# A state-space layer with a mixture of experts on eight cores: the chain of twelve sums moved from GpSimd's tensor operations to adding transfers

**Profile.** One profiled execution on the slowest core, in us unless ns is written; L12 is line 12 of the kernel. 1 busy time (PEld: TensorE's weight loads), 2 busy tenths in 40 slices (PEclk: granted clock), 3 DMA queues, 4 the chain that ended last, 5 costly groups with the idle time before them and its releaser, 6 DMA issues.

```text
span 152.7 us, 2793 instructions; the slowest of 8 cores (151.8 to 152.7 us)
## 1 busy us (share of the span) xinstructions
PE 140.0 (92%) x936; PEld 118.4 (78%) x936; DVE 108.3 (71%) x194; ACT 100.7 (66%) x195; POOL 94.0 (62%) x90
## 2 busy tenths in 40 slices
PE   7797879879989989999999999999999999999970
PEld 5575648445547969899999986889899999999960
DVE  1476899999997795799988984630676556666731
ACT  4777999999999969883574571136456556465410
POOL 4400459999999999999999999924432003031001
PEclk9999999999999999999999999999999999999998
DMA  5693767825685513547400000000000000000011
GB/s 134 182 288 103 119 154 224 254 57 155 205 113 147 173 38 122 159 131 180 99 0 2 6 0 0 0 0 4 0 0 4 0 0 0 0 4 0 0 37 34
DMA packets 11506, 11.94 MB, mean 78 GB/s; under 512 B 1213, under 2 KB 7397, under 8 KB 11493
## 3 DMA queue, kind: packets, MB, share of 16 engines
q1 hardware_dynamic: 11205, 11.68, 29.1%
q10 hardware_dynamic: 288, 0.09, 0.3%
HBM read 11.45 MB, written 0.33 MB: 77 GB/s over the span
## 4 chain that ended last, share of the span: by engine, by line
PE 53%; DMA 15%; POOL 12%; DVE 9%; issue 6%; ACT 1%; POOLq 1%; SPq 1%; DVEq 0%
DMA b_rep<-bc_dram 12%; PE ps_f L520 7%; PE ps_d L477 6%; PE ps_d L481 6%; PE ps_d L478 6%; POOL slots L1133 6%; PE ps_c L481 3%; PE ps_c L477 3%; PE ps_c L478 3%; PE ps_f L518 3%; PE ps_f L517 3%; PE ps_f L516 3%; PE ps_y L440 2%; DVE xn L879 2%; POOL rstd L1117 2%
## 5 line engine op out<-in xcount | busy, mean ns | idle before, releaser
L1133 POOL TENSOR_TENSOR slots<-u,b_rep 128x512 f32<-128x512 f32 x31 | 39.0, 1275 | 11.5 <-DVE b_rep L944 9.0
L951 DVE TENSOR_TENSOR_SCAN slots<-ps_d,slots 128x512 f32<-128x512 f32 (+1 forms) x33 | 38.4, 1180 | 1.4 <-POOL slots L1133 0.9
L1164 POOL TENSOR_TENSOR wd_lo<-w_down,wd_hi 128x512 fp32r<-128x512 f32 x8 | 10.8, 1360 | 24.0 <-ACT wd_hi L746 24.0
L477 PE MATMUL ps_d<-x_hi,w_lo 128*128 128x256 f32 x84 | 24.8, 296 | 0.0
L752 ACT ACTIVATE sg<-ps_d 128x512 f32<-128x512 f32 x21 | 12.5, 596 | 18.3 <-PE ps_d L481 18.3
L481 PE MATMUL ps_d<-x_lo,w_hi 128*128 128x256 f32 x84 | 23.4, 279 | 0.0
L478 PE MATMUL ps_d<-x_hi,w_hi 128*128 128x256 f32 x84 | 23.4, 278 | 0.0
L1011 DVE TENSOR_TENSOR hm<-sg,ps_d 128x512 f32<-128x512 f32 x21 | 14.3, 680 | 8.8 <-PE ps_d L481 7.2
L1158 POOL TENSOR_TENSOR w_lo<-w_stage,w_hi 128x1024 fp32r<-128x1024 f32 x8 | 19.0, 2375 | 0.0
L427 PE MATMUL ps_y<-slots,ident 128*128 128x512 f32 x30 | 15.2, 606 | 1.8 <-DVE slots L960 1.8
L477 PEld LDWEIGHTS ps_d<-x_hi,w_lo 128*128 128x128 f32 x84 | 15.8, 188 | 0.4 <-issue 0.3
(11 more groups left out here) (175 smaller groups left out, 335.4 us busy)
## 6 DMA issues: line engine op xcount, KB each, us to landing
b_rep<-bc_dram SPq DMA_DIRECT2D x14, 256.0 KB, 6.0
w_stage<-wg SPq DMA_DIRECT2D x8, 256.0 KB, 3.1
w_stage<-wu SPq DMA_DIRECT2D x8, 256.0 KB, 4.1
w_down<-wd SPq DMA_DIRECT2D x8, 256.0 KB, 6.5
w_sb<-w SPq DMA_DIRECT2D x2, 256.0 KB, 5.0
xf<-x SPq DMA_DIRECT2D x2, 128.0 KB, 3.4
win_sb<-win SPq DMA_DIRECT2D x1, 256.0 KB, 3.9
out<-xn SPq DMA_DIRECT2D x2, 128.0 KB, 1.9
```

Of the source, the lines that this page charges most:

```text
L477: mm(dst[:, tile(i)], w_lo[:, e, part, f], x_hi[:, c, :], start=True, stop=False)
L951: nc.vector.tensor_tensor_scan(slot(g)[:, at], decay(g)[:, at], slot(g)[:, at], 0.0, ALU.mult, ALU.add).then_inc(scanned, 1)
L1133: tt(both(slot(g)), both(u[:, c, :]), twice(b_rep[:, q % B_RING, tile(g % 2)]), ALU.mult).then_inc(w_ready, 1)
```

**Old kernel.**

- time, median of 2 runs: 154.26 us (154.18 to 154.34)
- the profiled execution: 154.47 us
- its span, slowest core (all cores): 152.7 us (151.8 to 152.7)
- granted TensorE clock, all cores: 0.991 to 0.997
- busy: PE, DVE, ACT, POOL: 140.0, 108.3, 100.7, 94.0 us
- busy from 84 to 90 us: PE, DVE, ACT, POOL: 6.00, 6.00, 4.40, 5.84 of 6.00 us
- share of the DMA engines, 60 to 66, 66 to 72, 72 to 78, 78 to 84 us: 0.73, 0.50, 0.33, 0.01

**Computes.**

```python
def _mamba(x, ...):                      # x: 16 x 256 x 128, d_inner 256, d_state 16
    xi, z = jnp.split(x @ in_proj_w.T, 2, axis=-1)
    xc = silu(causal_conv4(xi) + conv_b)
    dt, Bmat, Cmat = split(xc @ x_proj_w.T)
    dt = softplus(dt @ dt_proj_w.T + dt_proj_b)
    dA = jnp.exp(dt[..., None] * -jnp.exp(A_log))
    dBx = dt[..., None] * Bmat[:, :, None, :] * xc[..., None]
    def step(h, inp):
        dA_t, dBx_t, C_t = inp
        h = dA_t * h + dBx_t
        return h, jnp.einsum('bdn,bn->bd', h, C_t)
    y = scan(step) + D * xc
    return (y * silu(z)) @ out_proj_w.T

x = x + _mamba(_layernorm(x, ln1_g, ln1_b), ...)
x_attn = x + relu(_layernorm(x, ln2_g, ln2_b) @ ffn_w1.T + ffn_b1) @ ffn_w2.T + ffn_b2
x = _layernorm(x_in + x_attn)
# eight experts, all applied to every row, hidden 128, ffn 512
x = _layernorm(x + sum_e (silu(x @ Wg[e]) * (x @ Wu[e])) @ Wd[e])
```

**Change tried.** Each of the twelve sums `add(n)` is issued by GpSimd as a transfer from the slot to `chain`, both in SBUF, with addition as its accumulating operation. A transfer raises its semaphore by 16 in place of 1, so the three waits on `chained` count in sixteens. Everything else, and the order of all engines, stays.

```diff
             def sum_chain():
-                pe.wait_ge(chained, CHAIN)
+                pe.wait_ge(chained, DMA * CHAIN)
                 pe.wait_ge(read_out, steps(NS + 13))
                 mm(ps_y[:, :], ident[:, :], chain[:, :], start=True, stop=False)
@@
                     if before < NS:
                         pool.wait_ge(y_summed, steps(before))
                     else:
-                        pool.wait_ge(chained, before - NS + 1)
+                        pool.wait_ge(chained, DMA * (before - NS + 1))
                 tt(both(slot(g)), both(u[:, c, :]), twice(b_rep[:, q % B_RING, tile(g % 2)]), ALU.mult).then_inc(w_ready, 1)
@@
                 if n == 0:
                     pool.wait_ge(dx_ready, 1)
                 else:
-                    pool.wait_ge(chained, n)
+                    pool.wait_ge(chained, DMA * n)
                 pool.wait_ge(read_out, steps(NS + n))
-                tt(chain[:, :], chain[:, :], slot(NS + n), ALU.add).then_inc(chained, 1)
+                pool.dma_start(chain[:, :], slot(NS + n), accum_op=ALU.add).then_inc(chained, DMA)
```

**Estimate beforehand.** The prediction took the chain of transfers, each waiting for the last one's landing, to bound the kernel: 13.5 us more, less 0.9, then the last landing, a stall of about 14 us; 154.3 + 14 = 168 us, range 160 to 179.

**After the run.** The kernel now needs 13.6% more time.

The changed kernel takes 175.32 us (174.91 to 175.73), 1.136 times the time before, 95% interval 1.131 to 1.141. The range of the prediction holds it; its middle, 168 us, was 7 us too low.

A forecast was written before the change was run, and what follows sets the result against it.

The forecast's parts named there:

- the stretch has a slack near 1 us: At 54 to 90 us, TensorE reaches the chain's sum at 90.55 us, 1.2 us after GpSimd's last addition ends.
- A link of 3.8 us: Each transfer waits for the last one's landing, taken as 3.8 us; loads of the same 256 KB took 3.1 to 6.5.
- the links are alike and the first three transfers gain time: Seven of eight intervals over additions 3 to 11 take 3.8 us each; additions 0 to 2 save 0.9 us.
- forecast stall of 13.8 us: TensorE, wanting the chain at 90.55 us, waits until the last transfer lands near 104.4 us, about 14 us.
- the prediction's own addition: Additions 3 to 11: 7 x 3.8 = 26.6 us plus one interval of 4.65 us makes 31.3, 13.5 more than before.
- the stall itself is the whole price: At TensorE's sum of the chain, only the stall of about 14 us is added to the kernel's 154.3 us.
- an issue costs GpSimd 1 us: Twelve issues on GpSimd, estimated at 1 us each, replace additions of about 1.3 us, saving 0.3 us each time.
- nothing behind gives time back: All of chunk 1's rest follows the late sum of the chain, so the stall of about 14 us reaches the end.

**Why the prediction was right on the side and short on the size.**

**The cause.** The twelve sums, 0 to 11, are one chain: each adds to what the one before left in the same buffer. As tensor operations of GpSimd they cost 1.3 us each and nothing between them. As transfers they cost 0.56 us of GpSimd but some 3.6 us from the issue of one to the issue of the next (a link), as the first must have landed, and GpSimd waits for that in its program, with scan inputs and weight halves behind it. GpSimd stood 22.5 us, and TensorE began the sum of the chain at 109.4 in place of 90.55 us. Shown by a run: with the same twelve transfers going in turn to three buffers, so that none waits for its neighbour, the kernel took 158.66 us and not 175.32; before the change it took 154.26, and 154.51 in the runs beside that one. Of the 4.2 us that stay there its trace shows 3.35: TensorE begins the sums 1.3 us later and takes 2.0 us more for them, with two buffers more to sum. GpSimd still waits 5.2 us in that kernel for a slot that its transfer has not let go; whether the 1.3 us come from this was not tried apart. With only the last three sums as transfers the kernel took 163.83 us.

**That the stretch has a slack near 1 us: right.** TensorE had wanted the chain 1.2 us after the last addition. With the last three sums alone as transfers the last one landed at 97.5 us, where the last addition had ended at 89.4 us before, so 8.1 us later, and TensorE began 7.0 us late, so 1.1 us were slack.

**A link of 3.8 us: right in size, by a guess between bounds.** It was chosen between the 3.1 and 6.5 us of loads of the same size. Away from other traffic it is 3.6 to 3.8 us, once 3.95. Copies without the addition had a link of 2.5 us and the kernel took 165.0 us; additions of a quarter of the bytes had one of 2.64 us and the kernel took 164.7 us. So the addition of 256 KB brings 1.1 us, and three quarters of the bytes 1.0 us. The adding transfers landed after 2.4 us with 64 KB and 3.4 us with 256 KB, which leaves, as an estimate from these two sizes, 2.1 us that no saving of bytes takes away. So it is not the size of the transfers that costs most here, but that each waits for the one before.

The Trainium skill, "DMA: Bandwidth & Descriptors", section "Anatomy of one DMA — SWDGE (gpsimd) path", fits a GpSimd transfer as about 2.0 us plus its bytes over 436 GB/s, which gives an estimate of 2.6 us for 256 KB. The plain copy landed after 2.3 us, near it, and the adding one after 3.4, which that estimate would have set too low. The same page of the Trainium skill says, under "Two DMAs through the same engine are not ordered", that the order of dependent transfers comes from the completion semaphore, for which the issuing engine waits. The kernel has that wait; no run here left it out.

**That the links are alike and the first three transfers gain time: this step failed, by 5 us.** The prediction took 3.8 us for seven of the eight intervals behind sum 3, and a gain of 0.9 us from the first three transfers. The issues of sums 3 to 11 did span 33.3 us where the prediction had 31.25: one link took 6.9 us beside loads of 1 MB, the other ones mostly less than assumed. And sum 3 began 2.4 us late rather than 0.9 early. GpSimd had stood 0.95 us in front of sum 1, and 2.95 us in front of sum 2, as the transfer of sum 1 took 8.3 us to land beside loads that kept the DMA engines at a share of 0.84. The landing of the last one took 0.4 us less than assumed. Together: 3.3 + 2.1 - 0.4 = 5.0 us, on a forecast stall of 13.8 us, gives the 18.8 us by which TensorE was late. With most of the loads beside the long link cut or moved, it fell from a median of 7.0 us over the cores to 4.7 us. Shorter transfers don't help there: the plain copies had a long link of 5.7 to 7.9 us in that place. By the prediction's own addition links of 2.5 us would have given about 158 us (an estimate: 7 x 2.5 + 4.65 us), and with the copies the kernel took 165.0 us.

**That the stall itself is the whole price: this step was missing 2.5 us.** The forecast let the time grow by the stall alone. The 5.4 us wait for the last transfer left TensorE at its lower clock: the granted clock was 0.50 from 108 to 114 us, the 1.2 GHz level, and the sums right behind the wait took 5.6 us against 3.0. With 50 matmuls of zeros in that wait the clock was 1.00, the same sums took 3.0 us and the kernel 172.2 to 173.3 us. An earlier wait of 11.3 us had lowered the clock as well, 0.53 from 90 to 96 us, but at that place GpSimd set the pace: TensorE caught up and waited 5.4 us for the last transfer. On the span, 13.8 + 5.0 + 2.5 us, with 0.2 us gained behind, make the 21.2 us measured (a rounding of 0.1 us aside).

**That an issue costs GpSimd 1 us: too high.** The next operation starts 0.56 us after it. It made no difference, as GpSimd waited for landings anyway: it was busy 4.3 us less and the kernel was 21 us slower.

**That nothing behind gives time back: right.** From the projections behind the sums to the end it was 59.1 us before and 59.0 us after.

**What to carry to other kernels.**

An accumulation that is moved to transfers must be priced by its links, not by its issues: count the sums that depend on each other, take the time from one issue to the next (3.6 us here for 256 KB), and compare it with what stands between two sums. It can pay only where that is longer than a link, or where several buffers take turns, and the slots' own reuse must be far enough away too. No run here gained: even with three buffers in turn the kernel took 158.66 us against 154.51. To the price belong the loads that run beside it, and the lower clock of TensorE behind a wait that the change makes.

**What was not expected of the hardware.**

- An adding transfer from SBUF to SBUF by GpSimd is neither free nor slow: 256 KB landed after 3.3 to 3.4 us, and after 2.3 us as a plain copy, with 0.56 us of GpSimd's time each.
- The same transfer beside loads took up to 8.3 us to land on the same core. Beside the last loads it took 4.8 to 8.0 us from issue to issue over the cores, and still 5.6 to 7.9 us as a plain copy or with a quarter of the bytes.
- In the kernel with three transfers the first one took longer with no load under way: 4.05 to 5.15 us to the next issue over the cores, against 3.84 to 3.87 us for the one behind it. Its cause is open.
